# Twelve tiles from the first half of the tokens head the expert stage

### Which function is being tuned?

```python
scores = sigmoid(x @ gate_w.T)
topk_w, topk_idx = top_k(scores, 2)
topk_w = 2.5 * topk_w / (topk_w.sum(-1, keepdims=True) + 1e-20)
shared = silu(x @ ws_gate) * (x @ ws_up) @ ws_down
g, u = einsum('th,ehm->etm', x, w_gate), einsum('th,ehm->etm', x, w_up)
eo = einsum('etm,emh->eth', silu(g) * u, w_down)        # 16 experts, H = 256, M = 128
routed = einsum('te,eth->th', route, eo)                # route holds topk_w at topk_idx
x = x + gb * (routed + shared)
```

### What was edited?

Twelve tiles head the expert stage that are full once the first half of the tokens is scattered. A small table of these twelve is made during the last batch's attention, and their rows are loaded into twelve buffers of their own, in memory that attention has done with. The big table numbers its tiles from twelve on and is made in six steps between the first of the expert tiles; only tile 12 waits for it, for the pads and for all scatters. All 16 pads are issued from one queue. The combining starts 12 tile steps later, and 22 blocks instead of 24 are loaded before all outputs are out.

```diff
+    EARLY = 3 * UNROLL
+    FULL_BY = 3
+    EARLY_AT = HALVES - GPB
+    TABLE_AT = 4
+    assert ((FULL_BY + 1) * GROUP * P * TOPK - NE * (P - 1)) / P > EARLY - 1
...
+        full_c = sb("full_c", [P, NE])[:]
+        full_end = table_mem[2][:, 0:NE + 1]
+        full_sel = wmod_flat[:, 6 * P:6 * P + 2 * EARLY * NE].rearrange("p (n t e) -> p n t e", n=2, t=EARLY)
+        full_sum = table_mem[5][:, 0:2 * EARLY].rearrange("p (n t) -> p n t", n=2)
...
+        first_xt = [p_flat[:, n * DX:(n + 1) * DX] for n in range(H * P // DX)]
+        first_xt += [wmod_flat[:, 12 * P + n * DX:12 * P + (n + 1) * DX] for n in range(EARLY - len(first_xt))]
+
+        def xt_tile(t):
+            return first_xt[t] if t < EARLY else xt[:, t % UNROLL, :]
+
+        def xt_loads(t):
+
+            return max(t // UNROLL + 1, EARLY // UNROLL) * 16
...
-        AHEAD = 2 * (HALVES - 2)
+        AHEAD = 2 * (HALVES - 2) - 1
...
         def half_loaded(h):
-            return (h + 1) * PER_HALF + NE
+
+            started = lambda h: (h + 1) * PER_HALF + NE
+            return started(h) if h >= FULL_BY else min(started(h) + EARLY, started(FULL_BY))
...
+            def load(row, k, t=SURE):
+                sp.dma_start(xt_tile(t) if t < EARLY else xt[:, k, :], slots[ds(row, P), :]).then_inc(xt_in[k], 16)
+
+            sp.wait_ge(S["early_ready"], 1)
+            sp.wait_ge(S["at_pt"], B * (HG + 1))
+            for s in scattered:
+                sp.wait_ge(s, 2 * 16 * TOPK * (FULL_BY + 1) // GPB)
+            for t in range(EARLY):
+                if t % UNROLL == 0:
+                    rows = table(SP, TABLE + t, UNROLL, ROWS - P)
+                load(rows[t % UNROLL], t % UNROLL, t)
             sp.wait_ge(S["tables"], 1)
             pad_experts(sp, SP, 0)
+            pad_experts(sp, SP, NE // 2)
             sp.wait_ge(S["tables"], 2)
-
-            def load(row, k):
-                sp.dma_start(xt[:, k, :], slots[ds(row, P), :]).then_inc(xt_in[k], 16)
 
             def load_rows(d):
                 p, i = divmod(d, PAIR)
+                if RING <= p < AHEAD:
+                    sp.wait_ge(S["out_ready"], (p - RING + 1) * PAIR)
...
-            for t in range(SURE):
+            for t in range(EARLY, SURE):
                 k, n = t % UNROLL, t // UNROLL
                 if k == 0:
                     rows = table(SP, TABLE + t, UNROLL, ROWS - P)
-                if t == 0:
+                if t == EARLY:
                     sp.wait_ge(S["pad_dmas"], 16 * (SPARE + NE))
                     for s in scattered:
                         sp.wait_ge(s, 2 * 16 * TOPK * B)
-                if n > 0:
-                    sp.wait_ge(ex_tr_ps[k], n)
-                    sp.wait_ge(row_ready[k], n)
+                used = n if t >= EARLY + UNROLL else 1
+                sp.wait_ge(ex_tr_ps[k], used)
+                sp.wait_ge(row_ready[k], used)
...
-            act.wait_ge(S["tables"], 1)
-            pad_experts(act, mybir.EngineType.Activation, NE // 2)
-
-            act.activation(e_neg[:], val_all[:].rearrange("p k t -> p (k t)"), ACT.Exp, scale=-1.0)\
-                .then_inc(S["e_ready"], 1)
-
-            act.activation(silu_first[:], ones_row[0:1, 0:1], ACT.Silu)
-            act.wait_ge(S["tables"], 2)
...
+                if half == EARLY_AT:
+                    last = mm(bank[3][:, D + GROUP * NE:D + (GROUP + 1) * NE], ones_b[:], counted_b[:, FULL_BY + 1, :],
+                              start=True, stop=True, skip_group_check=True)
...
+            def ex_tr(k, n, t=None):
+
+                pe.wait_ge(xt_in[k], n * 16 if t is None else xt_loads(t))
+                x = xt[:, k, :] if t is None else xt_tile(t)
+                for c in range(C):
+                    last = transpose(bank[k % 2][:, c * P:(c + 1) * P], x[:, c * P:(c + 1) * P])
+                last.then_inc(ex_tr_ps[k], 1)
+
             gate_up(B, 0)
             rank(HALVES - 1, 0, PART, TILES - 3)
             act_tr(B, 0)
             down(B, 0, part=HALVES - 1)
             act_tr(B, 1)
+            pe.wait_ge(S["early_ready"], 1)
+            e = table(PE, 0, UNROLL, (NE - 1) * 2 * M)
+            ex_tr(0, 1, 0)
             rank(HALVES - 1, PART, GROUP, TILES - 2)
             pe.wait_ge(S["rt_ch"], RT_CH * HALVES + RT_PAIR - AFTER_COUNTED)
-            mm(bank[0][:, 0:SEG], ones_b[:], counted_b[:, 1:, :].rearrange("p l e -> p (l e)"), start=True, stop=True)\
+            mm(bank[5][:, 0:SEG], ones_b[:], counted_b[:, 1:, :].rearrange("p l e -> p (l e)"), start=True, stop=True)\
                 .then_inc(S["cnt_ps"], 1)
             down(B, 1, part=HALVES)
-
-            pe.wait_ge(S["seg_ready"], 1)
-            mm(bank[4][:, 0:2 * P], ones_b[:], seg_diag[:].rearrange("p n t -> p (n t)"), start=True, stop=True)\
-                .then_inc(S["seg_ps"], 1)
-            down(B, 2)
-
-            pe.wait_ge(S["tables"], 2)
+            pe.wait_ge(S["lg_ready"], TILES)
+            pe.wait_ge(S["act_t_sb"], TILES)
...
-            e = table(PE, 0, UNROLL, (NE - 1) * 2 * M)
-            ex_tr(0, 1)
             for t in range(SURE):
                 k, n = t % UNROLL, t // UNROLL + 1
                 if t < SURE - 1:
-                    ex_tr((k + 1) % UNROLL, n if k < UNROLL - 1 else n + 1)
+                    ex_tr((k + 1) % UNROLL, None, t + 1)
                 if t == 1:
                     pe.wait_ge(S["y_added"], TILES)
                 ex_gu(k, n)
+                if t == 0:
+                    down(B, 2)
+                if t == TABLE_AT:
+
+                    pe.wait_ge(S["seg_ready"], 1)
+                    mm(bank[4][:, 0:2 * P], ones_b[:], seg_diag[:].rearrange("p n t -> p (n t)"), start=True, stop=True)\
+                        .then_inc(S["seg_ps"], 1)
                 if t >= 1:
                     ex_dn((k - 1) % UNROLL, e[(k - 1) % UNROLL], n if k >= 1 else n - 1, t >= 3)
+                if t == EARLY:
+                    pe.wait_ge(S["tables"], 2)
...
+                    rt_done = v.tensor_scalar(full_c, bank[3][:, D + GROUP * NE:D + (GROUP + 1) * NE], 1.0 / P,
+                                              -(P - 1) / (2.0 * P), ALU.mult, ALU.add)
+                    rt_done.then_inc(S["tb"], 1)
...
+            def early_table(step):
+
+                if step == 0:
+                    tb.n += 1
+                    dve.wait_ge(S["tb"], 1)
+                    tb.done(v.tensor_scalar(full_c, full_c, ROUND, None, ALU.add))
+                    tb.done(v.tensor_scalar(full_c, full_c, -ROUND, None, ALU.add))
+                    tb.done(v.tensor_tensor_scan(full_c, ones_row[:, 0:NE], full_c, 0.0, ALU.mult, ALU.add))
+                    v.memset(full_end[:, 0:1], 0.0).then_inc(S["tb"], 1)
+                    tb.n += 1
+                    tb.done(v.tensor_scalar(full_end[:, 1:], full_c, float(EARLY), None, ALU.min))
+                    tb.done(v.tensor_tensor(seg_k[:, 0:NE], full_end[:, 1:], full_end[:, 0:NE], ALU.subtract))
+                else:
+                    number = expert_no[:, 0:EARLY]
+                    tb.done(v.tensor_tensor(full_sel[:, 0], full_end[:, 1:].unsqueeze(1).to_broadcast([P, EARLY, NE]),
+                                            number.unsqueeze(2).to_broadcast([P, EARLY, NE]), ALU.is_le))
+                    tb.done(v.tensor_tensor(full_sel[:, 1], full_sel[:, 0],
+                                            seg_k[:, 0:NE].unsqueeze(1).to_broadcast([P, EARLY, NE]), ALU.mult))
+                    tb.done(v.tensor_reduce(full_sum, full_sel, AX.X, ALU.add))
+                    v.tensor_copy(tile_e[:, 0:EARLY], full_sum[:, 0]).then_inc(S["tb"], 1)
+                    tb.n += 1
+                    v.tensor_scalar(tab[:, 0:EARLY], full_sum[0:1, 0], NE - 1.0, 2.0 * M, ALU.min, ALU.mult)\
+                        .then_inc(S["tb"], 1)
+                    tb.n += 1
+                    tb.done(v.tensor_tensor(full_sum[0:1, 1], number[0:1], full_sum[0:1, 1], ALU.subtract))
+                    tb.done(v.scalar_tensor_tensor(full_sum[0:1, 1], full_sum[0:1, 0], float(CAP), full_sum[0:1, 1], ALU.mult,
+                                                   ALU.add))
+                    v.tensor_scalar(tab[:, TABLE:TABLE + EARLY], full_sum[0:1, 1], float(P), None, ALU.mult)\
+                        .then_inc(S["early_ready"], 1)
+
+            def expert_table(step):
+
+                if step == 0:
+                    dve.wait_ge(S["cnt_ps"], 1)
+                    v.tensor_tensor(misc[:, 0:NE], bank[5][0:1, SEG - NE:SEG], expert_row[0:1, :], ALU.add)\
+                        .then_inc(S["tables"], 1)
+                    tb.done(v.tensor_scalar(seg_c, bank[5][:, 0:SEG], 1.0 / P, (P - 1) / (2.0 * P), ALU.mult, ALU.add))
+                    tb.done(v.tensor_scalar(seg_c, seg_c, ROUND, None, ALU.add))
+                    tb.done(v.scalar_tensor_tensor(seg_k[:, NE:].rearrange("p (l e) -> p l e", e=NE),
```

(118 more changed lines are left out.)

### What did one profiled run look like?

One profiled execution on the slowest core, in us unless ns is written; L12 is line 12 of the kernel. 1 busy time (PEld: TensorE's weight loads), 2 busy tenths in 40 slices (PEclk: granted clock), 3 DMA queues, 4 the chain that ended last, 5 costly groups with the idle time before them and its releaser, 6 DMA issues.

```text
span 356.5 us, 6235 instructions
## 1 busy us (share of the span) xinstructions
PE 282.7 (79%) x1664; PEld 216.6 (61%) x1665; DVE 244.5 (69%) x924; ACT 152.2 (43%) x487; POOL 184.0 (52%) x225
## 2 busy tenths in 40 slices
PE   2977989998999899988982179999999989987200
PEld 2442757664767476655850078999987877876100
DVE  0482879799989997899688126544557867882770
ACT  2020363346424451438020135656666666663540
POOL 4501102733574266607557105666667868885771
PEclk9995798799989996999796569999999999998855
DMA  7975299911211021102226735555678888885692
GB/s 270 316 247 223 83 291 324 260 53 36 84 60 61 29 90 62 59 0 92 74 74 183 174 93 161 169 175 168 191 238 244 243 283 267 257 249 171 206 355 96
DMA packets 41219, 59.81 MB, mean 168 GB/s; under 512 B 5128, under 2 KB 29916, under 8 KB 41184
## 3 DMA queue, kind: packets, MB, share of 16 engines
q1 hardware_dynamic: 33200, 38.86, 37.3%
q0 software_dynamic: 6528, 17.90, 14.2%
q10 hardware_dynamic: 1456, 2.65, 2.4%
HBM read 33.57 MB, written 25.80 MB: 167 GB/s over the span
## 4 chain that ended last, share of the span: by engine, by line
PE 50%; DVE 25%; DMA 11%; issue 4%; ACT 4%; SPq 2%; ACTq 2%; POOL 1%; POOLq 0%; DVEq 0%
PE bank L1091 14%; PE bank L778 8%; PE bank L1101 6%; PE bank L961 5%; DMA p_win<-slots 5%; PE bank L928 3%; DMA slots<-pads 2%; PE bank L905 2%; DVE st L1197 2%; PE bank L981 2%; DVE centred L1209 2%; DVE h_sb L1215 2%; PE bank L943 2%; PE bank L807 2%; DVE xs L1237 2%
## 5 line engine op out<-in xcount | busy, mean ns | idle before, releaser
L571 POOL DMA_INDIRECT ys<-pt_win,row_i x72 | 71.3, 991 | 52.0 <-issue 26.0
L532 POOL DMA_INDIRECT slots<-h_sb,slot_i x64 | 63.1, 985 | 67.5 <-DVE slot_i L1282 51.3
L1091 PE MATMUL bank<-ht,w_now 128*128 128x128 f32 x576 | 78.2, 280 | 0.0
L1091 PEld LDWEIGHTS bank<-ht,w_now 128*128 128x128 f32 x576 | 72.3, 197 | 0.6 <-ACT ht L599 0.4
L599 ACT ACTIVATE ht<-bank 128x256 f32<-128x256 f32 x104 | 39.7, 382 | 27.6 <-PE bank L778 26.7
L778 PE MATMUL bank<-ident,p_win 128*128 128x128 f32 x208 | 39.1, 284 | 15.4 <-DMA p_win<-slots 14.3
L1514 DVE TENSOR_TENSOR act_t<-bank,sg 128x128 f32<-128x128 f32 x72 | 20.8, 289 | 43.3 <-ACT sg L735 42.8
L778 PEld LDWEIGHTS bank<-ident,p_win 128*128 128x128 f32 x208 | 27.0, 144 | 33.0 <-DMA p_win<-slots 21.5
L599 ACT ACTIVATE pt_win<-bank 128x256 f32<-128x256 f32 (+1 forms) x88 | 37.3, 424 | 21.3 <-PE bank L1101 12.6
L961 PE MATMUL bank<-w_route,ht 128*128 128x272 f32 x128 | 41.1, 448 | 4.5 <-ACT ht L599 2.9
L1101 PE MATMUL bank<-w_dn,act_t 128*128 x144 | 43.7, 386 | 0.8 <-DVE act_t L1514 0.8
(11 more groups left out here) (235 smaller groups left out, 471.7 us busy)
## 6 DMA issues: line engine op xcount, KB each, us to landing
p_win<-slots SPq DMA_DIRECT2D x72, 129.0 KB, 2.5
xs<-in_L_attn_x_dram SPq DMA_DIRECT2D x4, 1024.0 KB, 10.0
wmod_sb<-ys SPq DMA_DIRECT2D x12, 256.0 KB, 3.8
slots<-pads SPq DMA_DIRECT2D x20, 129.0 KB, 7.2
out_dram<-xs SPq DMA_DIRECT2D x20, 128.0 KB
mod_bc<-mod_rows_out SPq DMA_DIRECT2D x4, 512.0 KB, 5.7
w_dn<-in_L_ffn_w_down_dram SPq DMA_DIRECT2D x1, 2048.0 KB, 13.8
h_sb<-ys SPq DMA_DIRECT2D x8, 256.0 KB, 3.8
```

The lines of the kernel that those rows point to most:

```text
L532: pool.indirect_dma_start(out=slots, out_offset=bass.IndirectOffsetOnAxis(ap=slot_i[:, k, j:j + 1], axis=0), in_=h_sb[:, j, :], in_offset= ...
L571: pool.indirect_dma_start(out=ys, out_offset=bass.IndirectOffsetOnAxis(ap=row_i[:, col:col + 1], axis=0), in_=y_sb[:, k, :], in_offset=Non ...
L1091: last = mm(bank[2 + k % 2][:, half * P:(half + 1) * P], w_now[:, k % 2, c, half * M:(half + 1) * M], ht[:, k, c, :], start=(c == 0), stop ...
```

### How fast was the old version?

| what | value |
|---|---|
| time, median of 3 | 364.01 us |
| profiled execution: time, span | 358.23 us, 356.5 us |
| busy: TensorE, VectorE, ScalarE, GpSimd | 79%, 69%, 43%, 52% of the span |
| expert tiles run (outputs scattered) | 72 |
| chain that ended last, by engine | PE 50%, DVE 25%, DMA 11% |
| pads, from issue to landing | 7.2 us median |

### What did the forecast say?

TensorE was taken as nearly idle before the expert stage (2.80 us busy in 18.80), waiting for count, table, pads and first load. Terms -16, +3, +4, -1.5, +3, "about -8 to -12", taken as -11: 353 us, 345 to 361 in 8 of 10 cases.

### What happened to the run time?

New time over old: 0.9614, so faster.

The kernel after took 347.89 us (median of 4, 346.47 to 347.95) beside 362.35 us for the kernel before: a ratio of 0.9614 (95% interval 0.9535 to 0.9693). The execution of the kernel before at 398.45 us was a disturbed one and is not in the ratio; the other three have a mean of 361.50 us, the four of the kernel after 347.55 us, 14.0 us apart. The traced pair differs by less: 358.23 us and 347.95 us, with spans of 356.5 and 346.2 us, 10.3 us apart. The traced execution of the kernel before is faster than all of its timed ones, that of the kernel after is near its median; so the traces show where the time went, and the timed runs how much it was.

What follows compares the result with a forecast made beforehand.

Steps and rivals of the forecast that it cites:

- The first tile starts 16 us earlier: Start of the expert stage: twelve tiles fill TensorE's wait, so the first starts near 191 us instead of 207: -16 us.
- The small table costs 3 us in the last batch: Last batch: the small table, two weight copies and register loads, some 17 short instructions on busy VectorE: +3 us.
- The big table's steps between the tiles, and the pads on one queue, cost 4 us: Among early tiles: about 5 us of VectorE steps partly fit slack; 16 pads may reach tile 12 slightly late: +4 us.
- Six fewer blocks among the tiles save 1.5 us: Expert tiles during combining, at 1.75 us each before: six fewer blocks fall among them: -1.5 us.
- The tail grows by 3 us: Tail: six blocks return, GpSimd adding one every 0.69 to 0.83 us, partly hidden in the final loads' wait: +3 us.

Runs made afterwards that it cites:

- second trace of the change: The kernel after, unchanged, run again on another chip beside the kernel before: ratio 0.9676 (0.9592 to 0.9761), median 348.27 us beside 361.22 us.

### Why was the prediction right?

The main cause is the filled wait. Before, TensorE worked 2.80 us in the 18.8 us between the last routing step and the first expert tile, while the table, the pads and the first load went by; after, it worked 16.45 us of the same stretch, and the first tile's activation came 15.8 us earlier. With the same kernel's twelve head tiles held back until the pads had landed, and all else left in, it took 368.34 us: 5.9 us more than the kernel before on the same chip (362.42 us), and 20.4 us more than the change on another chip. On the same chip the change with 24 blocks loaded ahead, which costs and brings nothing that shows, took 351.55 us, 16.8 us less than the held kernel. In the traces the held kernel's first tile came 21.3 us behind that of the change and its last tile 20.4 us behind, so nearly all of a head start passes through the 72 tiles.

Point by point, as the prediction put its sum:

- *The first tile starts 16 us earlier.* Right: its activation moved from 210.42 to 194.64 us.
- *The small table costs 3 us in the last batch.* Too dear. The same late addition to x ran at 187.34 us before and at 188.59 us after, 1.25 us later; and those 1.25 us are already in the 15.8 us of head start. On another chip it ran at 189.16 us without the small table (the kernel before with only the later combining) and at 190.41 to 190.76 us in three kernels with it, again 1.25 to 1.6 us. Head start and table together were put at 13 us and came to 15.8 us.
- *The big table's steps between the tiles, and the pads on one queue, cost 4 us.* Mis-sized, and the wrong cause. From tile 0 to tile 18 the lead shrank by 2.2 us. Tile 12 did not wait: its load went out at 207.23 us and its transposes followed the tile ahead without a gap at 211.56 us. The one stall of the head tiles, 1.6 us at tile 6, is GpSimd's: the first store of an expert tile stood behind the last row scatters, was issued at 198.92 us and took 5.78 us, and ScalarE waited for its buffer. With four of the table's six steps moved to later tiles the stall stayed at tile 6; with the head tiles held back, and the table's steps at the same tiles, there was none. In five traces with the head start it is 1.4 to 3.4 us long. Another 1.3 us of the 2.2 go at tiles 15 to 18, where the weights of the tokens are now worked out; the kernel before paid about 0.7 us for that step at tiles 5 to 7.
- *Six fewer blocks among the tiles save 1.5 us.* In the two traces 0.5 us (lead 13.6 us at tile 18, 14.1 us at the last), but it had been 16.2 us at tile 56; in a second trace of the change 3.4 us (lead 13.0 and 16.3 us). One trace can't size this term. Put alone on the kernel before, the later combining saved 2.8 us among the tiles and gave 4.6 us back behind them: 363.50 us against 362.42 us.
- *The tail grows by 3 us.* It grew by 3.8 us, from 25.2 to 29.0 us (to 30.1 us in the second trace of the change). The chain of waits of the kernel before and of the kernel after, at the last store and at the final loads:

Before:

```profile
334.17 2.48 DMA ys<-pt_win,row_i
...
338.45 4.28 DMA w_gu<-ys
```

After:

```profile
320.25 4.40 DMA ys<-pt_win,row_i
...
326.13 4.56 DMA w_gu<-ys
```

  The last store took 1.9 us longer. Busy time while it ran, before and after (the last two numbers are the DMA engines' busy share and GB/s):

```profile
334.17:336.65 2.48, 0.00 (x0) 0.00 (x0) 2.38 (x7) 1.35 (x4) 2.46 (x4) 1.00 0.31 111
...
320.25:324.65 4.40, 0.00 (x0) 0.00 (x0) 4.23 (x11) 2.39 (x5) 4.37 (x7) 0.81 0.93 337
```

  The DMA engines were 0.93 busy while it ran, 0.31 before: loads and saves of the blocks left over go out at about the same time. With the later combining alone on the kernel before it took 5.64 us. That the busy engines are what makes the store longer is read from these rows and not tested by itself. Behind the final loads the chain holds seven blocks instead of five, at 0.86 us each another 1.7 us. Loading two blocks more ahead did not shorten the tail (29.9 us beside 30.1 us on one chip), because these loads, and the saves behind them, which wait for GpSimd's additions, then held up the final loads in the queue: they went out 7.4 us behind the last store, not 6.1 us.

"DMA: Bandwidth & Descriptors" of the Trainium skill, "Anatomy of one DMA", gives a DMA from GpSimd about 2.0 us and its bytes at 436 GB/s; for the 128 KB of a store that makes an estimate of 2.3 us. The trace before agrees at its end (2.48 us); at 4.40 and 5.78 us among busy DMA engines the store was far from it, and the measurement decides.

The terms themselves add up to -7.5 us (-16 + 3 + 4 - 1.5 + 3); the forecast took -11 us, gave no reason for the other 3.5 us, and counted from 364.01 us, 2.5 us above the mean of 361.50 us that the ratio rests on. The mechanism and the main term were right; that the rest came out inside the range is in part luck. The traces give -15.8 + 2.2 - 0.5 + 3.8 = -10.3 us, the second trace of the change beside the same trace before -15.7 + 2.7 - 3.4 + 4.8, which is -11.5 us before rounding, and the means of the timed runs -14.0 us (the ratio on another chip, 0.9676, makes -11.7 us). The costs were read from how long an engine would be busy, not from whether anything waited for it.

The 3.7 us between the first pair of traces and the timed runs are mostly the kernel before: its traced execution (358.23 us) was 3.3 us faster than the mean of its timed ones. Why its executions scatter so isn't settled. In a run of the kernel before with only the later combining, on another chip, the last row of pads took 9.29 us on the chain instead of 7.95 us, and the first tile came 3.2 us later, of which 1.8 us were there in the last routing step already. So the time that the wait takes varies, and the change takes it off the path. That this makes up the difference is argued, not shown.

### What carries over to other kernels?

A wait in front of a stage can be filled with the part of the stage whose inputs have long been there, if that part gets its own small table and its own buffers; read its worth from the idle time of the engine that the stage needs, and take off only what something waits for. Then look at the in-order queues: the first store of the early work stood behind older scatters on GpSimd, and, with two blocks more loaded ahead, the last loads stood behind saves on SyncE. What is put off to fill the hole, here the combining, comes back behind the last tile.

### What was not expected of the hardware?

A store's row on GpSimd says little of when its data is out. The first expert store has a row of 0.96 us and freed its buffer 5.78 us after it was issued. "Perfetto Trace Analysis" of the Trainium skill, "DMA Instruction — SWDGE (GPSIMD)", says that such a row ends when the descriptors are written and not when the data has moved; the trace agrees.

A short wait can cost twice, and its length doesn't tell whether it will. In the run with the table's steps moved, TensorE stood still for 1.95 us at the stall, ahead of the matmuls of tile 7, and the granted clock then was 0.53 and 0.50 until 211 us, the lower of its two levels (1.2 GHz): tiles 7 and 8 lost 1.55 us. In the kernel after TensorE stood still for 1.14 us at the same place, and in the first run with 24 blocks loaded ahead for 2.95 us, and both times the clock stayed at 1.00. What makes the difference is not shown here.
